# A wait on landed gathers ahead of the second gather of each tap, in a deformable-convolution kernel on one core

**Profile.** How to read it: one execution, slowest core, us unless ns; L and a number is a source line. 1 busy time by engine, 2 the same in 40 slices (tenths; PEclk the granted TensorE clock), 3 DMA queues, 4 the chain that set the end, 5 groups by cost and what they waited for, 6 DMA issues and landing times. The chain is left out here.

```text
span 6419.6 us, 66678 instructions
## 1 busy us (share of the span) xinstructions
PE 5200.8 (81%) x16608; PEld 2622.3 (41%) x16608; DVE 4854.8 (76%) x6696; ACT 2641.4 (41%) x6416; POOL 3901.1 (61%) x4363
## 2 busy tenths in 40 slices
PE   4988888788887888888787878876665748999998
PEld 4333333333333333333233333322222327777777
DVE  2888978888788888878888887878777065666664
ACT  0344434343333434333333333333333633666663
POOL 1777777777777777777777777777776001222221
PEclk9999999999999999999999989998887878999999
DMA  7787878777777777777777777777776565555555
GB/s 223 225 243 223 241 232 243 229 223 221 226 227 219 226 224 223 222 226 218 229 216 234 210 232 210 230 212 229 220 213 209 196 221 186 150 148 148 150 151 180
DMA packets 593375, 1362.63 MB, mean 212 GB/s; under 512 B 108104, under 2 KB 273864, under 8 KB 591312
## 3 DMA queue, kind: packets, MB, share of 16 engines
q0 software_dynamic: 327680, 1044.66, 56.1%
q1 hardware_dynamic: 237088, 295.80, 14.5%
q10 hardware_dynamic: 28336, 19.10, 1.0%
HBM read 1243.49 MB, written 115.72 MB: 212 GB/s over the span
## 5 line engine op out<-in xcount | busy, mean ns | idle before, releaser
L478 POOL DMA_INDIRECT G<-table,om x3840 | 3631.6, 946 | 1224.4 <-issue 1154.1
L775 PE MATMUL ps_y<-sT,R 128*128 128x512 f32 x3840 | 2013.2, 651 | 24.8 <-ACT yb L530 24.8
L640 DVE TENSOR_TENSOR G<-G,ps_w 128x1536 f32<-128x1536 f32 x960 | 1681.3, 1751 | 465.0 <-DMA G<-table,om 449.4
L514 ACT ACTIVATE ps_a<-G,om 128x128 f32<-128x128 f32 x3840 | 1192.8, 357 | 1841.4 <-DMA G<-table,om 1160.7
L763 PE MATMUL ps_t<-ident,acc 128*128 128x128 f32 x3840 | 659.0, 297 | 925.5 <-DVE acc L651 910.2
L763 PEld LDWEIGHTS ps_t<-ident,acc 128*128 128x128 f32 x3840 | 430.4, 146 | 1676.8 <-DVE acc L651 1571.6
L522 ACT ACTIVATE sT<-ps_t 128x512 f32<-128x512 f32 x960 | 572.1, 596 | 1077.8 <-PE ps_y L775 1075.9
L775 PEld LDWEIGHTS ps_y<-sT,R 128*128 128x128 f32 x3840 | 718.3, 207 | 590.6 <-issue 588.9
L1574 DVE TENSOR_TENSOR vl<-ps_v,vh 128x512 fp32r<-128x512 f32 x1024 | 658.3, 686 | 332.7 <-ACT vh L1523 332.7
L1508 POOL DMA_DIRECT2D ut<-spec_dram x512 | 262.5, 513 | 892.2 <-PE ps_v L1589 636.6
L644 DVE TENSOR_TENSOR ps_a<-G,ps_a 128x512 f32<-128x512 f32 x960 | 668.6, 696 | 128.1 <-ACT ps_a L514 28.5
(11 more groups left out here) (183 smaller groups left out, 2397.4 us busy)
## 6 DMA issues: line engine op xcount, KB each, us to landing
tt<-kern_dram SPq DMA_DIRECT2D x512, 192.0 KB, 3.4
G<-table,om POOLq DMA_INDIRECT x3840, 3.7
y_dram<-yb SPq DMA_DIRECT2D x64, 512.0 KB, 4.7
yin<-y_dram SPq DMA_DIRECT2D x16, 2048.0 KB, 8.2
ut<-spec_dram POOLq DMA_DIRECT2D x256, 96.0 KB, 3.3
spec_dram<-spec_hi SPq DMA_DIRECT2D x64, 256.0 KB, 2.6
ut<-spec_dram POOLq DMA_DIRECT2D x256, 48.0 KB, 2.9
om_dram<-om_next SPq DMA_DIRECT2D x60, 150.0 KB, 3.5
```

Of the source, the lines that this page charges most:

```text
L478: pool.indirect_dma_start(G[k % RING][:, j, :], None, tables[g // GI], bass.IndirectOffsetOnAxis(ap=om[g % 2][:, j, 0, k:k + 1].bitcast(I3 ...
L514: last = nc.scalar.activation(ps_a[:, j, :], G[k % RING][:, j, 0:C], ACT.Copy, scale=om[g % 2][:, j, 1, k:k + 1])
L640: nc.vector.tensor_tensor(three, three, ps_w[:, :, h:h + 1].to_broadcast([128, 12, C]) .rearrange("p (j c) d -> p j c d", j=4), ALU.mult). ...
L775: last = nc.tensor.matmul(ps_y[:, half, :], R[:, k, 128 * half:128 * half + 128], sT[n % 2][:, :], start=(k == t0), stop=(k == ends[br] - 1))
```

**Timings so far.**

| what | value |
|---|---|
| time, median of 3 runs | 6417.4 us (6416.95 to 6420.21) |
| the profiled execution's own time | 6421.26 us |
| its span in the profile | 6419.6 us |
| busy: TensorE, VectorE | 5200.8 us (81%), 4854.8 us (76%) |
| busy: GpSimd, ScalarE | 3901.1 us (61%), 2641.4 us (41%) |
| GpSimd's gathers: first and last start | 118.9 us, 4943.4 us |
| queue of the gathers: share of 16 DMA engines | 56.1% |
| mean granted TensorE clock | 0.935 |

**Computes.**

```python
def bilinear_sample(x, py, px):          # x: (B, 128, 64, 64)
    y0, x0 = jnp.floor(py), jnp.floor(px)
    ...                                  # gather(yi, xi): values at the clipped positions, 0 outside
    wy, wx = (py - y0)[:, None], (px - x0)[:, None]
    return (v00 * (1 - wy) * (1 - wx) + v01 * (1 - wy) * wx
            + v10 * wy * (1 - wx) + v11 * wy * wx)

def deform_conv(x, off_w, off_b, mod_w, mod_b, reg_w, k, pad):
    offset = conv2d(x, off_w, off_b, pad)
    mask = 2.0 * jax.nn.sigmoid(conv2d(x, mod_w, mod_b, pad))
    ...
    sampled = bilinear_sample(x, py, px) * mask[:, None]
    return jnp.einsum('bckhw,ock->bohw', sampled, reg_w.reshape(O, C, k * k))
```

**Modification.** Ahead of the second gather (j = 1) of each step from the seventh on, GpSimd now also waits until the four gathers of the step before have landed. The first gather (j = 0) is issued as before, and nothing else is touched.

```diff
@@ -491,6 +491,8 @@
                         pool.wait_ge(table_written, 16 * 8 * GI)
                 pool.wait_ge(blended, n + 1)
                 for j in range(4):
+                    if j == 1:
+                        pool.wait_ge(gathered[(k - 1) % RING], ((n - 1) // RING) * 64 + 64)
                     gather(g, k, j)
 
         @block.scalar
```

**Estimate beforehand.** GpSimd's issue of gathers was taken to set the pace; with the wait a step becomes 3.7 + 0.25 + 2.5 = 6.45 us against 5.0, so 954 x 1.44 = 1,370 us on 6417 gives 7,790 us, range 7,600 to 7,930.

**Effect.** Run time went up by 25.5%.

| what | before | after |
|---|---|---|
| time, median of 8 runs each | 6418.41 us (6416.95 to 6421.27) | 8052.36 us (8047.21 to 8059.26) |
| ratio, 95% interval | | 1.2546 (1.2533 to 1.256) |
| span in the profile | 6419.6 us | 8051.3 us |
| gathers, first and last start | 118.9, 4943.4 us | 118.9, 6575.9 us |
| one step of four gathers (second gather to second gather): middle, mean | 5.00, 5.00 us | 6.47, 6.72 us |

The change costs 1,634 us. All of it lies in this stage: the last gather starts 1,632 us later, and what follows it is as long as before (from the last blend's start to the end of the span 1,471.8 us before and 1,471.6 us after). The last row is worked out from every gather of both timelines, 953 intervals: 953 x (6.717 - 5.004) = 1,632 us.

A forecast was written before the change was run, and what follows sets the result against it.

The forecast's parts named there:

- two side sums: Whole kernel: 7,550 us if GpSimd does not answer late, 7,950 us if stores and spills slow the landings.
- GpSimd's issue of gathers sets the pace: Gather stage before the change: starts 1.25 us apart, 5.0 us a step of four, 954 steps about 4,775 us.
- The ring of six buffers runs empty: Gather stage before the change: VectorE waits for the landing even though there are six buffers.
- The wait puts a DMA's latency into the loop: Second gather of each step: would start at 2.5 us, must now wait 3.7 us for the landing.
- 3.7 us to landing, 0.25 us for GpSimd's answer, 2.5 us for two gathers, 6.45 us in all: One step of four gathers after the change: 6.45 us against 5.0 before.
- The sum is 954 x 1.44 us: Whole stage: every step carries the wait and nothing hides it, adding 1,370 us to 6417.
- landings slowed by the stores and spills: Gather stage: stores and spills, so far free for GpSimd, could delay awaited landings and push the time to 7,950 us.
- The strongest way to not slower: Landings: with fewer gathers in flight they come within 2.5 us, the wait is never felt, 6,417 us; within 0.2% chance 0.02.

**Why the prediction had the mechanism and missed the size.**

The measured outcome is 8,052 us, 25.5% over the 6,418 us of before, and its main cause is that the new wait closes a loop through a landing: GpSimd may issue three of four gathers only after the last gather issued for the step before has landed, 3.74 us after its start, and issuing fills only 2.5 us of that time; so a step that took 4 x 1.25 = 5.0 us takes 6.47 us in the middle case and 6.72 us on average. Forecast were 7,790 us, in a range of 7,600 to 7,930. The point is 262 us short of the measured time, and the time lies outside the range. (The prediction's two side sums, 7,550 us without a late answer and 7,950 us with slowed landings, lay outside its own range too; the measured time is beyond both.) Point by point:

- **"GpSimd's issue of gathers sets the pace": right. "The ring of six buffers runs empty": only half the time.** In the kernel before, 937 of 953 steps lay between 4.90 and 5.05 us, and the loss of the change is GpSimd's added idle time to within 2 us (1,636 of 1,634 us). But VectorE started right with the landing (within 0.3 us) in only 488 of 954 steps; in the others it was behind. The sum didn't use it.
- **"The wait puts a DMA's latency into the loop": right, and shown.** With the same wait put on the step before the last one, whose data has landed by then, the kernel took 6424.05 us, against 6423.53 for the kernel before in the same session (ratio 0.9999, 0.9989 to 1.0008); so it isn't the wait as an instruction. With the wait one gather later in the step it took 6,737 us and one gather earlier 9,566 us (one run each): the step changed to 5.18 and 8.17 us from 6.47 us in the middle case. The first is 1.29 us less, one gather; the second is one gather of 1.25 us more and 0.45 us of a slower answer.
- **"3.7 us to landing, 0.25 us for GpSimd's answer, 2.5 us for two gathers, 6.45 us in all": right for the common step.** The trace has 3.74, 0.23 and 2.50 us, 6.47 us in all. The 0.25 us were luck, though. They leaned on a gather that seemed to answer a blend within 0.34 us, and that gather had nothing to wait for. The gather at 4934.63 us is the first of step 958 and needs the blend of step 952, which had ended at 4916.62; the blend that ended at 4934.29 was that of step 955. It is the same with the gather at 1931.44 us, the first of step 358: it needed the blend of step 352, which had ended 18.7 us before.

```profile
1912.09 0.69 DVE L651 TENSOR_TENSOR acc<-G,ps_a 128x512 f32<-128x512 f32 x1
```

  In the middle case GpSimd issued a step's first gather 17.6 us after the blend that it needs, and the 0.30 us of idle time before these gathers are the usual ones between two gathers. The releaser in the view is only the update of the semaphore that came last.
- **"The sum is 954 x 1.44 us": here it failed.** The sum took the middle landing for every step. As long as GpSimd did not wait for a landing, a late one cost it nothing; once each landing is waited for, its mean counts, late ones and all. The mean answer to a landing is 4.22 us where the middle one is 3.97, and the mean step is 6.72 us, not 6.47. That is 953 x 0.247 = 235 us of the 262 missed, and it has two parts: 182 us are landings (the last gather of a step lands after 3.71 us in the middle case and 3.90 on average), and 53 us are 39 pauses of GpSimd of 1.36 us (see the last section). The first part could have been known: the page gives the median alone, but in the trace of the kernel before the last gather of a step already landed after 3.73 us in the middle case and 3.90 on average, 162 us over 953 steps. The other 27 us missed are the 0.02 to 0.03 us a step by which the common step and its rounding were short (6.45 less 5.0 is 1.45, and the sum took 1.44). The prediction named "landings slowed by the stores and spills" as a push to 7,950 us, but as an edge and with no size behind it, and left it out of the likeliest case.
- **What the late steps are.** 173 of 953 steps took over 6.82 us, and these hold 247 us over the middle case (the quicker steps give 12 back). The 63 steps around a store of a branch's result (512 KB, four a group) hold 106 us; without 60 of the 64 stores the kernel took 7963.24 us, 89 us less, which settles that part. Outside them, 32 late steps have a pause of GpSimd (44 us). In 38 late steps packets of another transfer of the program (a window of the input, the offsets, the table) were in flight during the wait; these hold 53 us. The last 48 late steps hold 39 us, and in each of them the only packets in flight beside the gathers' were of the instruction queues, 8 or 16 KB each. The page after counts them (queue: packets, MB, share of 16 engines):

```profile
q8 instruction: 104, 1.70, 0.1%
q14 instruction: 167, 1.37, 0.1%
```

  Of all 141 steps without a pause in which such packets alone crossed the wait, 48 were late; of the 665 steps without a pause that nothing crossed, none was. So these packets go with the late landings, but no run isolated them or the transfers of the 38 steps.
- **"The strongest way to not slower: the 3.7 us are mostly queueing and shrink with fewer gathers in flight": it did not happen.** The DMA engines' share fell from 0.76 to 0.58 in the stage, and the last gather of a step still took 3.76 us in the middle case to VectorE's start. With the wait ahead of the first gather the share fell to 0.47, and the time was 3.71 us. In that kernel the first gather of a step starts when all gathers before it have landed, and it still took 3.30 us to land in the middle case, against 3.68 us for the last of the four. So at most some 0.4 us of it are queueing behind the gathers ahead, and 3.3 us are latency. By the Trainium skill, page "DMA: Bandwidth & Descriptors", section "Anatomy of one DMA — SWDGE (gpsimd) path", most of a DMA's fixed cost is the wait for the last byte's receipt, not its setup; that the landing hardly moves with load here agrees with a fixed cost, while no run tells the receipt from the setup. The Trainium skill's fit there, 2.0 us plus bytes over 436 thousand, gives an estimate of 2.6 us for the 262,144 bytes of one gather (a share of 128 rows of 2 KB); the trace has 3.7 us for this indirect one, from the start of the instruction, and the measurement decides.

**What to carry to other kernels.**

A wait on an issuing engine costs the latency of what it waits for, minus what that engine would have been busy with in between (here 3.97 us from the last gather to the answer, less 2.5 us of issue, is 1.47 us a step); so ask how far back the awaited thing lies. The same wait one step further back was free, and one gather later in the step it gave back 1.29 us. When a change makes an engine wait for every event of a kind, price it with the mean of that event, not with the median of the page: what the mean step has over the middle one was a seventh of the loss here (235 of 1,634 us), and most of it could be read before, in how the landings spread. And a releaser in a timeline row is no proof of a wait: see whether the idle time before the row is longer than that of its neighbours that waited for nothing.

**What was not expected of the hardware.**

- **A pause of GpSimd's own every 24 steps.** In 39 steps of the changed kernel GpSimd's second gather started not 0.26 but 1.62 us after the landing, and these steps are n = 28, 52, 76 and so on to 940, every 24 (96 gathers). Against VectorE's answer to the same landing it is 1.60 us instead of 0.24 in 35 of them; in the other four VectorE was late itself. From its timeline between 4036 and 4046 us:

```profile
4039.36 0.95 POOL L478 DMA_INDIRECT G<-table,om  x1 [0.30 <-issue]
4040.61 0.94 POOL L478 DMA_INDIRECT G<-table,om  x1 [0.30 <-issue]
4043.40 1.75 DVE L642 TENSOR_TENSOR G<-G,ps_w 128x1536 f32<-128x1536 f32 x1 [2.70 <-DMA G<-table,om]
...
4045.00 0.94 POOL L478 DMA_INDIRECT G<-table,om  x1 [3.44 <-issue]
```

  The page puts this idle time down to "issue", as no semaphore explains it. Neither the kernel before, nor the one with the wait on the step before the last, nor the one with the wait ahead of the third gather shows it; with the wait ahead of the first gather it comes at the same steps' second gather. What it is stays open. The Trainium skill, page "Runtime: NRT & Kernel Launch", section "Instruction fetch mechanics", tells of instructions fetched in blocks of 256 with a crossing that is mostly hidden; the trace has 104 packets of 16,384 bytes on one of its two instruction queues. A packet of an instruction queue was in flight in only 2 of the 39 pauses, and no run shows whether they are such crossings.
- **A second store was cheaper than the first.** Around a store of 512 KB a step grew by 1.68 us; two of them one after the other added 0.62 us more. When the store starts relative to the awaited gather seems to matter, by one step of each kind: with the gather already out 0.75 us ahead of the store, a landing was late by 0.7 us, and with the gather 0.46 us behind it, by 1.4 us. The averages go the same way (0.64 us a step with the wait ahead of the third gather, 1.68 with it ahead of the second).
- **TensorE's clock was lower where it had less to do.** Its granted clock in the same 3,000 us of the stage fell from 0.95 before to 0.88 after, and to 0.83 with the wait ahead of the first gather, of its full 2.4 GHz (each an average over stretches at 2.4 GHz and stretches at 1.2); its busy share fell with it, from 83% to 70% and 62%. It costs nothing that the runs show: in the stage GpSimd waits for landings, and TensorE for the blends that follow them.
